# Issuing the wide masks of the maxima banks ahead of the scores masks in the attention rounds of a two-layer attention and expert kernel

### What does this kernel compute?

```python
def reference(...):
    x = L0_attn_a_x
    x = x + _L0_attn_a_ref(_layernorm(x, axis=-1), ...)   # causal attention, cross and shifted scores
    x = x + _L0_ffn_ref(_layernorm(x, axis=-1), ...)      # 8 experts, top 2
    x = x + _L0_attn_b_ref(_layernorm(x, axis=-1), ...)   # causal attention in a window of 128
    x = x + _L0_ffn_ref(_layernorm(x, axis=-1), ...)
    return x

# in attention a
scores = (gt * scores_cross + (1.0 - gt) * scores_conv) * scale
causal = jnp.tril(jnp.ones((s, s), dtype=bool))
scores = jnp.where(causal[None, None], scores, -jnp.inf)
attn = jax.nn.softmax(scores, axis=-1)
out = jnp.einsum('bhqk,bkhd->bqhd', attn, V).reshape(b, s, H * hd)
return out @ Wo.T + bo
```

### Which lines change?

In `pair_round` the wait for the reductions and the wide masks of the maxima banks (banks 1 and 2 of `ps_scores[1]`) stand ahead of the scores masks and their wait for the exp, where they stood behind them. The near mask of the maxima and its waits stay last of the masks. No instruction is added or taken away.

```diff
                     maxima, scores = ps_scores[1], ps_scores[0]
+                    if live(n):
+                        if r == 0:
+                            pe.wait_ge(a.stack, 4 * n + 4)
+                        if r or later(n):
+                            pe.wait_ge(a.max, 8 * n + 2 * r)
+                        mask_wide(maxima, causal[:], window, 1)
                     if live(b):
                         if u == 0:
                             pe.wait_ge(a.negmax_rows, 16 * HG * (b + 1))
...
                         mask_wide(scores, window_kq[:, 0, :], window_kq, 0)
                         mask_near(scores, window_kq[:, 0, :])
                     if live(n):
-                        if r == 0:
-                            pe.wait_ge(a.stack, 4 * n + 4)
-                        if r or later(n):
-                            pe.wait_ge(a.max, 8 * n + 2 * r)
-                        mask_wide(maxima, causal[:], window, 1)
                         bank_0_read(b, u)
                         mask_near(maxima, causal[:])
```

### Where does the old version spend its time?

The page is one execution under the profiler, slowest core; times in us unless marked ns, Lnnn a source line. Parts: engine busy times, 40 slices in busy tenths (PEclk is TensorE's granted clock), DMA queues, the critical chain, the costliest instruction groups (busy, mean ns, idle before and its releaser), DMA issues.

```text
span 2173.0 us, 53910 instructions
## 1 busy us (share of the span) xinstructions
PE 1850.6 (85%) x18888; PEld 1401.9 (65%) x18888; DVE 1662.6 (77%) x4757; ACT 1179.3 (54%) x2094; POOL 817.2 (38%) x863
## 2 busy tenths in 40 slices
PE   2899999999973999999169999999999659999990
PEld 1555555555543999999135555555555359999990
DVE  4578999999866777777645888888888767777773
ACT  1466666666632666666026666666666336666650
POOL 0002322232243666656500122222222446666664
PEclk9999999999976999999659999999999879999995
DMA  3000000000004766766500000000000057767658
GB/s 108 2 4 16 20 20 19 18 18 19 18 22 144 234 230 228 228 227 230 165 1 4 8 18 17 17 18 17 18 17 18 25 182 234 230 227 228 230 187 237
DMA packets 127732, 212.07 MB, mean 98 GB/s; under 512 B 16456, under 2 KB 97994, under 8 KB 127178
## 3 DMA queue, kind: packets, MB, share of 16 engines
q1 hardware_dynamic: 109898, 172.74, 24.9%
q0 software_dynamic: 17408, 35.95, 4.9%
q10 hardware_dynamic: 256, 1.07, 0.2%
HBM read 167.49 MB, written 42.24 MB: 97 GB/s over the span
## 4 chain that ended last, share of the span: by engine, by line
DVE 25%; issue 25%; PE 21%; POOL 17%; ACT 6%; DMA 4%; SPq 2%; POOLq 0%; DVEq 0%; ACTq 0%
POOL y_by_token L591 11%; DVE negmax L1005 5%; ACT probs L667 5%; POOL probs L586 4%; PE ps_scores L1388 4%; DVE negmax L1000 4%; PE ps_scores L1379 3%; PE ps_scores L1423 3%; PE ps_scores L1392 2%; PE ps_work L1340 2%; PE ps_scores L1431 2%; DVE negmax L1026 2%; DVE qk_lo L1019 1%; DVE rows L1144 1%; DMA qk_stack<-negmaxT 1%
## 5 line engine op out<-in xcount | busy, mean ns | idle before, releaser
L667 ACT ACTIVATE probs<-ps_scores 128x1536 f32<-128x1536 f32 x256 | 371.2, 1450 | 69.3 <-PE ps_scores L1435 69.1
L591 POOL DMA_INDIRECT y_by_token<-probs,y_row x288 | 339.0, 1177 | 164.7 <-POOL probs L586 117.2
L631 ACT ACTIVATE gelu<-ps_scores,w 128x256 f32<-128x256 f32 x576 | 241.5, 470 | 245.6 <-PE ps_scores L1225 244.4
L884 DVE SCALAR_TENSOR_TENSOR probs<-ps_scores,w,gelu 128x256 f32<-128x256 f32 x576 | 252.3, 480 | 154.3 <-ACT gelu L631 154.2
L1223 PE MATMUL ps_scores<-moe_hi 128*128 128x256 f32 x1152 | 350.7, 304 | 4.0 <-DVE moe_lo L907 4.0
L548 POOL DMA_INDIRECT x_by_slot<-rows,slot_now x256 | 251.0, 980 | 252.4 <-DVE rows L1144 185.0
L1225 PE MATMUL ps_scores<-moe_hi,moe_lo 128*128 128x256 f32 x1152 | 326.5, 283 | 0.0
L1224 PE MATMUL ps_scores<-moe_lo,moe_hi 128*128 128x256 f32 x1152 | 326.3, 283 | 0.0
L1005 DVE TENSOR_REDUCE negmax<-ps_scores 128x4 f32<-128x1024 f32 x256 | 310.6, 1213 | 0.0
L1234 PE MATMUL ps_scores<-w,probs 128*128 128x128 f32 x2304 | 304.5, 275 | 2.0 <-DVE probs L884 2.0
L1000 DVE TENSOR_REDUCE negmax<-ps_scores 128x4 f32<-128x512 f32 x256 | 176.1, 688 | 159.2 <-PE ps_scores L1431 159.1
(11 more groups left out here) (213 smaller groups left out, 4412.7 us busy)
## 6 DMA issues: line engine op xcount, KB each, us to landing
w<-in_experts SPq DMA_DIRECT2D x144, 836.0 KB, 4.3
x_slots<-x_by_slot SPq DMA_DIRECT2D x144, 130.0 KB, 4.4
w<-y_by_token SPq DMA_DIRECT2D x64, 256.0 KB, 3.7
y_by_token<-probs,y_row POOLq DMA_INDIRECT x288, 3.4
qk_stack<-negmaxT SPq DMA_DIRECT2D x256, 8.0 KB
x_by_slot<-rows,slot_now POOLq DMA_INDIRECT x256, 2.4
out<-x SPq DMA_DIRECT2D x4, 1024.0 KB, 9.6
x_by_slot<-in_no_rows ACTq DMA_DIRECT2D x8, 130.0 KB, 3.8
```

Of the source, the lines that this page charges most:

```text
L591: pool.indirect_dma_start(out=y_by_token, in_=y[:, par, s_, :], in_offset=None, out_offset=bass.IndirectOffsetOnAxis(ap=y_row[:, par, s_:s ...
L631: last = nc.scalar.activation(gelu[:, c, :], ps_gate(c), ACT.Gelu, bias=w[:, par, B_GATE + c:B_GATE + c + 1])
L667: nc.scalar.activation(probs[:, u % 2, :], scores, ACT.Exp).then_inc(a.exp, 1)
L884: last = nc.vector.scalar_tensor_tensor(hid[:, par % 2, c, :], ps_up(c), w[:, par, B_UP + c:B_UP + c + 1], gelu[:, c, :], ALU.add, ALU.mult)
```

### How long did it take before?

| | before |
|---|---|
| median of 3 executions | 2173.22 us (2171.7 to 2174.79) |
| the profiled execution | 2174.79 us, span 2173.0 us |
| PE (TensorE matmul) | busy 1850.6 us, 85% |
| DVE (VectorE) | busy 1662.6 us, 77% |
| ACT (ScalarE) | busy 1179.3 us, 54% |
| POOL (GpSimd) | busy 817.2 us, 38% |
| granted TensorE clock, mean | 0.939 of full speed |

### What happened to the run time?

New time over old: 1.0064, so slower.

| | before | after |
|---|---|---|
| median | 2172.09 us (5 executions) | 2184.68 us (5 executions) |
| range | 2171.22 to 2174.79 us | 2182.62 to 2190.3 us |
| span of the profiled execution | 2173.0 us | 2182.6 us |
| ratio after / before | | 1.0064, 95% interval 1.0047 to 1.0081 |

The change makes the kernel slower by 0.64% (0.47 to 0.81%), which is 13.9 us (10.2 to 17.6).

The account below looks back on a forecast made before the run. The prediction took in-order TensorE, feeding a loop through VectorE's maxima and ScalarE's exp, as the bound in both attention stages. Its terms, 1.6 us in a plus 9.6 in b, gave about 11 us more: 2183 us, range 2171 to 2193.

Parts of the forecast that it names:

- That it would be slower, by about 11 us to 2183 us: Whole kernel: both attention stages together about 11 us longer, 2183 us; slower by over 0.2% had a chance of 0.71.
- Round 0 loses 0.25 us in attention a and 0.4 us in attention b: Round 0, both attention stages: TensorE stands for VectorE's wide reduction before all masks, losing 0.25 us (a) and 0.4 (b).
- Round 1 gives back 0.2 us in either stage: Round 1, both attention stages: maxima masks start right after the reduction instead of standing for the exp, gaining about 0.2 us.
- Round 3 has slack but for 0.1 us in attention b: Round 3: masks start up to 0.35 us late, but what follows has slack, except perhaps 0.1 us in attention b.
- The sum by batch, 0.05 in attention a and 0.3 in attention b, times 32 batches, nothing elsewhere: Both attention stages: round terms summed by batch, times 32 each, 1.6 + 9.6 us; stages between, with the experts, untouched.
- The rival, that round 0's late start is absorbed and only round 1's gain counts, 2160 us: Round 0's delay vanishes before the exp, which also awaits a ScalarE copy; 64 x 0.2 = 13 us gained; faster: chance 0.12.

### Why was the prediction right, and where its steps were off?

**The main cause.** The change issues TensorE's wide masks of the maxima banks, which wait for a VectorE reduction, ahead of the scores masks, which wait for ScalarE's exp. The kernel became slower (2172.09 to 2184.68 us, ratio 1.0064, interval 1.0047 to 1.0081) because TensorE, which runs its matmuls in order, now stands in round 0 of each batch for VectorE's wide reduction (of banks 1 and 2 of the maxima), 0.40 us in attention b. The scores masks are queued behind, although the ScalarE exp that they wait for had ended 1.5 us before they start. With the new order in round 0 alone the batch period grew by 0.26 us in attention a (17.68 to 17.94) and 0.45 us in attention b (18.33 to 18.78), more than the whole change costs (+0.20 and +0.40), and the kernel was slower by a ratio of 1.0066 (1.0048 to 1.0084).

**It is the wait, not the reordering by itself.** The same reordering in round 2 alone, where the exp and the reduction both end ahead of the masks, left both periods as they were to 0.01 us. The waits of the wide masks' matmuls for the reduction went from 2.6 to 43.5 us over the kernel, those for the exp from 26.5 to 1.9 us. The granted clock was 1.00 of full speed in the steady part of both stages, in both kernels, so it has no share in the longer periods.

**That it would be slower, by about 11 us to 2183 us.** The direction and the main mechanism hold. That 2183 us stands so close to the measured 2184.68 us is in part luck: the terms summed to too little by batch, were multiplied by too many batches, and the profiled execution was shorter by 6.8 us outside the steady loop for a reason that is not shown.

**Round 0 loses 0.25 us in attention a and 0.4 us in attention b.** With the new order in round 0 alone the periods grew by 0.26 and 0.45 us. The step was read from two rows of the trace before: when the reduction ends and when the scores masks start. From the start of the reduction to the last of the round's masks, the near one of the maxima (bank 0), it was 1.66 us in attention a and 1.90 in attention b; after the change it is 1.93 and 2.36, which is 0.27 and 0.46 us more. In attention b TensorE started 0.07 us after the reduction's end, which the prediction took as 0.04. In attention a the near mask had waited before too, for a ScalarE copy, and that wait is gone: taking it off the loss was the right correction.

**Round 1 gives back 0.2 us in either stage.** This was forecast because TensorE had stood there for the exp after the reduction had ended. The step missed in attention a. With the new order in round 1 alone the period fell by 0.19 us in attention b but only by 0.07 us in attention a, a third of the predicted size. The prediction looked in this round at the first two waits, exp and reduction, and not at the last mask's: the near mask of the maxima waits for a ScalarE copy of 0.69 us that reads its bank and runs right after the exp. In attention a that copy ended at 306.84 and the mask started at 306.90, held by it, so that it came 2.09 us after the start of the exp where it had come after 2.17; in attention b the masks ahead are twice as wide and the mask came 0.39 us after the copy's end. So more than half of the gain turned into a new wait in one stage, and it stayed whole in the other.

**Round 3 has slack but for 0.1 us in attention b.** With the new order in round 3 alone: 0.00 us in attention a and 0.11 in attention b, though the first mask there started 0.3 us later.

**The sum by batch, 0.05 in attention a and 0.3 in attention b, times 32 batches, nothing elsewhere.** Measured: 0.20 and 0.40. Most of the gap in attention a is the missed step of round 1; in attention b half of the gap is that round 0 cost 0.45 instead of 0.4. Only about 27 of a stage's 31 intervals are at the steady period, so 32 was too many: 27 x 0.60 = 16 us, against 11 predicted. The measured 13.9 us (10.2 to 17.6) holds both 11 and 16. In the profiled pair the steady and draining parts of the attention stages took 16.4 us longer and the rest 6.8 us less. Of this, 4.9 us lay where the two attention stages fill, which the sum had at nothing beyond the 32 batches; the experts' stage between them was 1.1 us shorter, and over six kernels with the same code there it took 457.1 to 459.5 us. What shortened the filling stays open.

**The rival, that round 0's late start is absorbed and only round 1's gain counts, 2160 us.** It fell in its first half: the copy of ScalarE ahead of the exp itself waits for TensorE, and in attention b ScalarE's idle time before it grew from 1.2 to 1.63 us instead of absorbing the delay. Its second half is real: with the new order in round 1 alone the kernel was faster, ratio 0.9953 (0.9936 to 0.9970), 10.2 us.

**TensorE keeps its order.** The Trainium skill, page "TensorE: Matmul & The Clock Gate", section "The mechanism", has matmuls start and end strictly in the order of the program. This trace agrees as to the starts: in round 0 after the change the exp that the scores masks wait for had ended at 1413.53, and they started at 1415.03, behind the maxima masks that started at 1414.59 after 0.40 us of idle TensorE.

### What carries over to other kernels?

When one in-order engine feeds two consumers, put first whatever is released first, and decide it round by round: in the second attention stage the same swap cost 0.45 us a batch in round 0 and gave 0.19 us in round 1, and the kernel with the swap in round 1 alone beat both. Read the end of each wait at that place from the timeline, down to the last instruction of the group, since an early start of the first three masks is worth little while the fourth is held. A period per batch, read from one instruction that comes once in each, showed differences of 0.1 us in a single profile that medians of whole executions could hardly part.

### What did the runs show that was not expected?

- The delays of the four rounds add within 0.04 us a batch: single effects of +0.26, -0.07, -0.01 and 0.00 us against +0.20 for all in attention a, +0.45, -0.19, -0.01 and +0.11 against +0.40 in attention b. In a loop of three engines I had expected more overlap between them.
- The stretch from the end of the first attention stage's batches to the first batch of the second differed by up to 4.0 us between profiled executions (523.54 to 527.55 us), a third of the effect under study. The experts' stage in it, which no kernel touched, differed by up to 2.4 us (457.1 to 459.5), and the filling of the second attention stage by up to 2.9 us (65.2 to 68.1), also where the reordered masks wait for nobody (66.1 with the new order in round 2 alone, 68.1 before).
